# A decoder layer on one core: a gather placed later, a weight split placed sooner, the order of digit products, and a second bank for two second layers

## The diff under test

- In the last sequence the numerators' gather moves from step 0 to step 1, behind the scores of step 2 (counted from 0) and ahead of the product of step 1; the output projection moves from step 1 to step 2.
- GpSimd splits the weights of expert 1 ahead of the lower digits of x for the first part, not behind them.
- The first layer's three products take the lower digits of x last, and wait for them only there; the first product waits for the higher digits.
- The second layers of (part 0, expert 1) and (part 1, expert 2) write bank 6 and wait for what frees that bank, and no longer for the addition before.

```diff
--- before.py
+++ after.py
@@ -204,7 +204,7 @@
             eng.tensor_tensor(lo, whole, hi.bitcast(F32), ALU.subtract).then_inc(done, 1)
 
 
-        PARTS = ((0, 0), (0, 1), (1, 0))
+        PARTS = ((0, 0), (1, 0), (0, 1))
 
         def load_ctx(sp, b, u):
             sp.dma_start(ctx_buf[u][:, :], ctx_t[bass.ds(b, 1)].rearrange("a d k -> d (a k)"))\
@@ -1262,10 +1262,10 @@
 
                 def last_of_all(j):
 
-                    if j == 0:
+                    if j == 1:
                         pe.wait_ge(gather_a.inv_ready, 1)
                         gather_a.multiply(0, PROJ_BANK)
-                    elif j == 1:
+                    elif j == 2:
                         pe.wait_ge(gather_a.att_ready, 1)
                         ffn.second.multiply(0, PROJ_BANK)
 
@@ -1828,6 +1828,10 @@
                 a, z = PARTS_OF_X[part]
                 return slice(a * P, z * P)
 
+            def down_bank(part, e):
+
+                return 6 if (part, e) in ((0, 1), (1, 2)) else 4 + part
+
             def last_sum(part, e):
 
                 return item(part, e - 1)
@@ -1874,8 +1878,8 @@
                                             xt_part[:, 0, cols].bitcast(F32), ALU.subtract)\
                              .then_inc(lo_ready, 1)
                 split_w1(0, 0, 0)
+                split_w1(1, 1, 0)
                 x_lo(0)
-                split_w1(1, 1, 0)
                 split_w1(2, 2, 0)
                 x_lo(1)
                 for e in range(3, NE):
@@ -1918,18 +1922,20 @@
 
                     cols = tokens(part)
                     nth = item(part, e)
-                    if isinstance(e, int) and e == 0:
-                        pe.wait_ge(lo_ready, part + 1)
+                    if e == 0:
+                        pe.wait_ge(hi_ready, part + 1)
                     pe.wait_ge(w1_split, 2 * e + 2)
                     for f in range(FC):
 
                         if not isinstance(nth, int) or nth > 0:
                             pe.wait_ge(gelu_done, FC * nth + f - 3)
                         for w, x_ in PARTS:
+                            if e == f == 0 and x_ == 1:
+                                pe.wait_ge(lo_ready, part + 1)
                             last = nc.tensor.matmul(ps[:, f, 0:cols.stop - cols.start],
                                                     w1_part[r][:, w, f * P:(f + 1) * P],
                                                     xt_part[:, x_, cols],
-                                                    start=(w + x_ == 0), stop=(w == 1))
+                                                    start=(w + x_ == 0), stop=(x_ == 1))
                         last.then_inc(up_done, 1)
 
                 def down(part, e, r):
@@ -1938,13 +1944,17 @@
                     nth = item(part, e)
                     pe.wait_ge(gelu_done, FC * nth + FC)
 
-                    if isinstance(e, int) and e == 0:
+                    if e == 0:
                         pe.wait_ge(acc_start, part + 1)
+                    elif (part, e) == (0, 1):
+                        pe.wait_ge(hi_ready, 2)
+                    elif (part, e) == (1, 2):
+                        pe.wait_ge(acc_done, item(0, 1) + 1)
                     else:
                         pe.wait_ge(acc_done, last_sum(part, e) + 1)
                     very_last = (part, e) == (1, NE - 1)
                     for t in range(a, z):
-                        to = ps[:, 5 + t - a, 0:P] if very_last else ps[:, 4 + part, (t - a) * P:(t - a + 1) * P]
+                        to = ps[:, 5 + t - a, 0:P] if very_last else ps[:, down_bank(part, e), (t - a) * P:(t - a + 1) * P]
                         for f in range(FC):
                             last = nc.tensor.matmul(to, hid[r][:, f, t * P:(t + 1) * P],
                                                     w_exp[r][:, W2_AT + f * P:W2_AT + (f + 1) * P],
@@ -2112,7 +2122,7 @@
                         dve.wait_ge(acc_done, item(part, e - 1) + 1)
                     for t in range(a, z):
                         last = nc.vector.scalar_tensor_tensor(
-                            out=acc[:, t, :], in0=ps[:, 4 + part, (t - a) * P:(t - a + 1) * P],
+                            out=acc[:, t, :], in0=ps[:, down_bank(part, e), (t - a) * P:(t - a + 1) * P],
                             scalar=comb[:, t, e:e + 1], in1=acc[:, t, :],
                             op0=ALU.mult, op1=ALU.add)
                     last.then_inc(acc_done, 1)
```

## What the kernel has to compute

```python
x = layernorm(x + self_attention(x))                 # with a bias by distance and head
x = layernorm(x + cross_attention(x, ctx))           # softmax(q k^T / sqrt(8) + mask) v, then Wo
# experts: 8 of them, the best 2 of each token, and a shared one; D_FF 512
routing = softmax(xf @ router_w.T + router_b)
sel_w, sel_idx = top_k(routing, 2); sel_w = sel_w / sel_w.sum(-1)
comb = zeros_like(routing).at[arange(U)[:, None], sel_idx].set(sel_w)
acc  = shared_ffn(xf) + sum_e comb[:, e] * (gelu(xf @ w1[e].T + b1[e]) @ w2[e].T + b2[e])
x = layernorm(x + acc)
```

## Where the time went without the edit

| | us |
|---|---|
| median of 3 runs | 430.63 |
| the profiled execution | 431.31, its span 430.0 |
| TensorE busy | 405.0 (94% of the span) |
| ScalarE busy | 257.1 (60%) |
| VectorE busy | 200.5 (47%) |
| GpSimd busy | 48.8 (11%) |
| gather of the denominators, 8 matmuls of 512 columns | 286.92 to 289.04 |
| gather of the numerators, the same shapes | 292.49 to 295.76 |
| first part's second comparison of this kind (L2068) | 0.19 |
| first part's first layer of expert 1 (L1929) | 316.87 to 319.86 |
| second layer of the first part, expert 1 (L1949) | 330.55 to 334.36, idle before it 0.74 <- L2114 |

### Its profile

One profiled execution on the slowest core, in us unless ns is written; L12 is line 12 of the kernel. 1 busy time (PEld: TensorE's weight loads), 2 busy tenths in 40 slices (PEclk: granted clock), 3 DMA queues, 4 the chain that ended last, 5 costly groups with the idle time before them and its releaser, 6 DMA issues.

```text
span 430.0 us, 17749 instructions
## 1 busy us (share of the span) xinstructions
PE 405.0 (94%) x8039; PEld 315.7 (73%) x8039; DVE 200.5 (47%) x494; ACT 257.1 (60%) x310; POOL 48.8 (11%) x62
## 2 busy tenths in 40 slices
PE   9898799999999999999999999998888999999992
PEld 5574476686677677677677677676768989999992
DVE  1588556446446546545545545634584411111114
ACT  4446655766776776776777777764676325444450
POOL 4312000000000000000000002020040024222002
PEclk9899999999999999999999999998999999999998
DMA  7700202210210220220220220021000021111001
GB/s 229 183 5 2 73 5 75 74 50 28 74 63 16 74 76 4 74 73 5 74 76 3 74 74 5 3 99 54 2 0 2 2 98 50 51 49 50 0 2 50
DMA packets 7102, 21.53 MB, mean 50 GB/s; under 512 B 1145, under 2 KB 3458, under 8 KB 7026
## 3 DMA queue, kind: packets, MB, share of 16 engines
q1 hardware_dynamic: 7026, 20.37, 14.9%
HBM read 19.91 MB, written 0.46 MB: 47 GB/s over the span
## 4 chain that ended last, share of the span: by engine, by line
PE 80%; DVE 7%; issue 7%; ACT 2%; POOL 1%; DMA 1%; POOLq 0%; ACTq 0%; DVEq 0%
PE ps L1177 19%; PE ps L1193 18%; PE ps L1032 10%; PE ps L1023 10%; PE ps L1949 9%; PE ps L1929 6%; PE ps L900 2%; ACT probs L1368 1%; PE ps L678 1%; PE ps L713 1%; DVE xt L922 1%; DMA contexts_or_experts<-in_experts 1%; PE ps L986 1%; DVE inv L840 1%; PE ps L1207 1%
## 5 line engine op out<-in xcount | busy, mean ns | idle before, releaser
L1368 ACT ACTIVATE probs<-ps,shift 125x896 f32<-125x896 f32 x192 | 179.4, 1005 | 83.7 <-PE ps L1177 82.9
L1177 PE MATMUL ps<-q_own,k_t 32*125 32x224 f32 x1536 | 92.7, 369 | 1.1 <-ACT probs L1368 1.1
L1177 PEld LDWEIGHTS ps<-q_own,k_t 32*125 32x125 f32 x1536 | 65.0, 181 | 37.6 <-ACT probs L1368 27.3
L1193 PEld LDWEIGHTS ps<-probs,values 125*32 125x32 f32 x3072 | 75.4, 110 | 20.6 <-issue 13.7
L1193 PE MATMUL ps<-probs,values 125*32 125x168 f32 (+1 forms) x3072 | 86.2, 261 | 1.3 <-ACT probs L1368 1.3
L2016 ACT ACTIVATE hid<-ps,b 128x512 f32<-128x512 f32 (+1 forms) x72 | 42.8, 636 | 47.9 <-PE ps L1929 47.8
L1949 PE MATMUL ps<-contexts_or_experts,hid 128*128 128x128 f32 x504 | 59.3, 275 | 2.2 <-DVE acc L2114 1.8
L1949 PEld LDWEIGHTS ps<-contexts_or_experts,hid 128*128 128x128 f32 x504 | 58.4, 192 | 3.1 <-issue 2.0
L1042 DVE COPY values<-ps 125x512 f32<-125x512 f32 x46 | 31.8, 692 | 45.8 <-PE ps L1032 45.2
L1032 PE MATMUL ps<-wts,contexts_or_experts 128*32 128x128 f32 (+1 forms) x1536 | 51.2, 274 | 0.8 <-DVE shift L1401 0.8
L1023 PE MATMUL ps<-contexts_or_experts,wts 128*32 128x500 f32 x384 | 49.2, 587 | 1.4 <-DVE q_t L1416 0.7
(11 more groups left out here) (159 smaller groups left out, 246.3 us busy)
## 6 DMA issues: line engine op xcount, KB each, us to landing
contexts_or_experts<-in_ctx_t SPq DMA_DIRECT2D x16, 750.0 KB, 4.4
contexts_or_experts<-in_experts SPq DMA_DIRECT2D x9, 512.0 KB, 3.3
x_and_y_cross<-in_mask SPq DMA_DIRECT2D x1, 656.2 KB, 13.3
const<-in_constants SPq DMA_DIRECT2D x1, 580.0 KB, 13.8
xt<-in_x_t SPq DMA_DIRECT2D x2, 224.0 KB, 2.6
xn<-in_x SPq DMA_DIRECT2D x1, 448.0 KB, 6.7
wts<-in_w_t SPq DMA_DIRECT2D x1, 384.0 KB, 4.6
out<-x_and_y_cross SPq DMA_DIRECT2D x1, 256.0 KB, 2.6
```

The source lines that it names most:

```text
L1177: last = nc.tensor.matmul(ps[0:KW, bank, at:at + GW], k_t[u][rows_, t * KW:(t + 1) * KW], q_own[u][rows_, :, :].rearrange("p h s -> p (h s ...
L1193: last = nc.tensor.matmul(ps[32 * g:32 * g + 32, OUT_BANK, at:at + w], values[u][0:KW, t, VC * h:VC * h + 32], probs[j % 2][0:KW, bank, fi ...
L1368: nc.scalar.activation(probs[j % 2][0:KW, 2 * pair:2 * pair + 2, :], ps[0:KW, 2 * pair:2 * pair + 2, 0:2 * GW], ACT.Exp, bias=shift[u][0:K ...
```

## Expected

TensorE, busy 94% of the span and running in order, was taken to bound the kernel through its waits for other engines. Gains 4.0 + 0.45 + 1.05 = 5.5 us gave 425.1 us, range 424.2 to 426.6.

## Timing with the edit

New time over old: 0.9865, so faster.

The changed kernel takes 425.12 us (median of 4 runs, 423.96 to 425.45) against 430.70 us: 5.6 us less, a ratio of 0.9865 (95% interval 0.9826 to 0.9903). Executions of one kernel differ by nearly as much as the change brings (25 more of the kernel before took 428.90 to 433.51 us, all counted as fast), so tenths of a microsecond are read from rows and not from whole times. The profiled execution's span is 423.7 us, 6.3 less than before; 0.73 us of that lies ahead of anything that the change touches (the second scores of the last sequence start at 288.24 instead of 288.97), so stretches are compared from there on by differences between two rows of the same trace.

What follows compares the result with a forecast made beforehand.

Steps and rivals of the forecast that it cites:

- three gains that were added up: Last sequence 4.0 us, start of the experts about 0.45, the other bank's removed wait 1.05: sum 5.5 us.
- the order in the last sequence: Last sequence, second scores to last product: last product starts near 301.05 instead of 305.05, 4.0 us gained.
- The split of expert 1's weights: First routing: comparison freed from GpSimd, routing chain 0.9 us sooner, first layer then the limit, about 0.45 us gained.
- The bank for the second part's expert 2: Experts, second part: the other bank removes a wait of 1.05 us in full.
- The two parts said to bring nothing: Experts: early first layer still meets GELU waiting for routing; bank removing 0.74 us wait still meets the addition at 335.39.
- The rival that TensorE's clock would fall to half behind the moved gather: Some 11 us of work behind the gather at half clock, costing 5.5 us: about 432 us; slower given 0.015.

## Looking back

### Why the prediction was right

It named 425.1 us and the kernel took 425.12 (from 430.70, ratio 0.9865, interval 0.9826 to 0.9903). The agreement to 0.02 us is luck: single runs of the changed kernel spread over 1.5 us and those of the kernel before over 4.6, and of the three gains that were added up two came out smaller (3.87 for 4.0 us, 0.43 for 0.45) and one larger (1.29 for 1.05). What is borne out is the three gains themselves, and a run bears on each alone.

**The main cause is the order in the last sequence.** The forecast said that TensorE, instead of waiting for VectorE's reciprocal and then gathering at a low clock ahead of the product and the next scores, would do the product in that wait and the gather behind the next scores: 4.0 us. The stretch from the second scores to the last product fell from 16.08 to 12.21 us, 3.87 us, and the kernel before with this move alone showed the same 12.21 us and took 426.91 us against 430.54. It works in two ways, and a run separates them. With the gather left in place and TensorE only kept busy by 17 idle matmuls during the wait, the gather took 2.0 us instead of 3.3 and the stretch became 1.55 us shorter (429.24 us in all). So 1.55 us of the 3.87 are the clock, and the other 2.32 us are waits that now have work in them: ScalarE's exponentials of step 2 run while TensorE gathers.

**The split of expert 1's weights** was forecast to bring 0.45 us, not by having the weights sooner but by taking GpSimd out of the way of a VectorE comparison in the routing. That is what happened: the comparison took 0.19 us instead of 1.08 and the transposes of the routing weights came 0.43 us sooner after the routing's exponential (5.19 us, 5.62 before). With the weights of expert 1 still split early, but two idle GpSimd operations put in where their split had been, the split of expert 2 lay beside the comparison as before; the comparison took 1.08 us again and the distance was 5.62 us. That only 0.43 of the 0.89 us arrive is also as forecast: the transposes stand behind a first layer that waits for GELU.
**The bank for the second part's expert 2** was forecast at the profile's wait of 1.05 us. The mechanism was right and the size was small by a quarter: 1.29 us in the changed kernel, 1.28 us with this part alone, and nothing given back in the 75 us that follow. The term was mis-sized because the idle time in a row counts from the end of the matmuls before it, while without a wait the next matmuls start before that end. A second layer of this shape lasts 2.84 us in the profile, but where nothing waits the work behind it starts 2.60 us after its start (343.45 to 346.05 in the kernel before). With the wait it was 3.89 us (348.24 to 352.13): 1.29 more, the 1.05 of idle time and 0.24 of overlap lost.

**The two parts said to bring nothing brought nothing.** The lower digits of x last: the first layer of expert 0 starts sooner and the next one waits 1.54 us for GELU, where it waits 1.11 with the digits in their old order. Bank 6 for the first part's expert 1: its second layer starts sooner by 0.89 us, and the next waits 0.63 us for the addition that stands behind the second routing in VectorE's order. With both undone the kernel took 425.32 us, and the second layer of expert 2 started 11.23 us behind that of expert 0, against 11.22 with them.

The sum by rows is 3.87 + 0.43 + 1.29 = 5.59 us, forecast 5.5. The rival that TensorE's clock would fall to half behind the moved gather did not come about: from the second scores of the last sequence (288.24) to 312 us, past the wait of 1.54 us for GELU, the granted clock was 1.00.

### What to carry to other kernels

When an engine that works in program order waits for another, look for the next independent item in its own list, and check which third engine is starved behind the wait: here the 2.11 us at TensorE had ScalarE idle for 5.59. Follow each saved wait to the next thing that two paths meet at; the bank that removed a wait of 0.74 us met an addition later and was worth nothing, its twin removed 1.05 us and was worth 1.29. A wait's price is better read from start to start, against the same work without a wait, than from its idle time. Before putting a wait down to the engine that the profile names, see whether the instruction keeps a fixed distance to another event over several kernels.

### What the runs showed of the hardware

- The idle wait costs more than its length. After 2.1 us without a matmul, TensorE's granted clock was 0.60 in the gather (matmuls of 512 columns start every 0.42 us at the end of it, and every 0.23 us in a gather with no fall: the levels of 1.2 and 2.4 GHz). With idle matmuls in the wait the granted clock stayed at 1.00 and 1.55 us came back. By the Trainium skill, "TensorE: Matmul & The Clock Gate", section "What's actually happening", the gate goes by how busy TensorE has been recently; this pair of traces agrees.
- Where the fall shows differs between executions, and it can be after its cause. In the trace of the kernel before, the granted clock is still 1.00 in the wait, the gather's first two matmuls run at full pace (292.49, 292.83), the third is slowed, and the slow pace holds from 293.43 into the product behind the gather. In the trace with only the second part's expert 2 in bank 6, where the wait is the same, all eight matmuls are slow from the first (291.40) and the product is not. The cost is the same: 16.08 and 16.05 us from the second scores to the last product.
- A VectorE operation of 0.19 us took 1.08 us while GpSimd worked on SBUF beside it, in all five traces that have GpSimd busy there, and 0.19 in the two that have not. The changed kernel still has one such meeting: the routing's subtraction of the maximum, ahead of the exponential, starts at 309.00 and takes 0.84 us beside a GpSimd operation that runs from 308.50 to 309.78; the same operation in the second routing, with GpSimd idle, takes 0.18. No run moved it, so what it costs is not shown.
